# A layer chain on eight cores: the dummy TensorE products at the gates and joins taken out

## The diff under test

```diff
-            step("Q", 0), slots("f1", 1, 10, 20), step("Q", 1), step("V", 0), step("V", 1), gates_T(1), kept_busy(2)
+            step("Q", 0), slots("f1", 1, 10, 20), step("Q", 1), step("V", 0), step("V", 1), gates_T(1)
             gates_logits(1), step("K", 2), step("K", 3, 0), gates_sums(1), step("K", 3, 1), sub_join(0, 0, 0)
             sub_join(0, 0, 1), step("TK", 2, 0), step("TQ", 0, 0), step("TK", 2, 1), step("TK", 3, 0)
-            sub_join(0, 0, 2), step("KQ", 0, 0), sub_join(0, 0, 3), step("G", 2, 0), step("G", 2, 1), kept_busy(2)
-            masked(2), step("G", 3, 0), kept_busy(2), sub_join(0, 1, 0), masked(3, 0), sub_join(0, 1, 1), kept_busy(2)
-            sub_join(0, 1, 2), sub_join(0, 1, 3), step("G", 3, 1), kept_busy(2), kept_busy(2), masked(3, 1)
-            step("TK", 3, 1), kept_busy(2), join(0, 0, 0), step("TQ", 0, 1), join(0, 0, 1), step("TQ", 1)
+            sub_join(0, 0, 2), step("KQ", 0, 0), sub_join(0, 0, 3), step("G", 2, 0), step("G", 2, 1)
+            masked(2), step("G", 3, 0), sub_join(0, 1, 0), masked(3, 0), sub_join(0, 1, 1)
+            sub_join(0, 1, 2), sub_join(0, 1, 3), step("G", 3, 1), masked(3, 1)
+            step("TK", 3, 1), join(0, 0, 0), step("TQ", 0, 1), join(0, 0, 1), step("TQ", 1)
...
-            sub_join(1, 0, 1), sub_join(1, 0, 2), sub_join(1, 0, 3), kept_busy(2), step("KQ", 2, 0), step("TQ", 3)
+            sub_join(1, 0, 1), sub_join(1, 0, 2), sub_join(1, 0, 3), step("KQ", 2, 0), step("TQ", 3)
...
-            step("V", 3, 0), step("V", 3, 1), join(1, 0, 0), join(1, 0, 1), step("KQ", 2, 1), kept_busy(2)
-            join(1, 1, 0), join(1, 1, 1), kept_busy(2), step("KQ", 3, 0), kept_busy(2), join(1, 2, 0), join(1, 2, 1)
+            step("V", 3, 0), step("V", 3, 1), join(1, 0, 0), join(1, 0, 1), step("KQ", 2, 1)
+            join(1, 1, 0), join(1, 1, 1), step("KQ", 3, 0), join(1, 2, 0), join(1, 2, 1)
```

## The computation

```python
x = x + 0.5 * ffn(layernorm(x))          # 128 -> 512 -> 512 -> 512 -> 128, silu gate, two gelus
x = x + attn(layernorm(x))
x = x + 0.5 * ffn(layernorm(x))

# attn, 8 heads of 128: q, k = l2norm(silu(n @ Wq)), l2norm(silu(n @ Wk)); v = silu(n @ Wv)
# alpha, beta = sigmoid(n @ Wa), sigmoid(n @ Wb); for each token t and head:
S = a_t * (S - (b_t * k_t) (k_t S)) + (b_t * k_t) v_t
o_t = q_t S
# x = x + o @ Wo, then a gelu layer of 512 with its own residual
```

## Baseline

| | |
|---|---|
| median of 3 runs | 213.48 us (212.0 to 213.69) |
| profiled execution | 213.52 us |
| its span on the slowest core, core 2 | 211.4 us (cores 208.8 to 211.4) |
| granted TensorE clock, cores 2 and 3 / the others | 0.987 / 0.999 to 1.000 |
| TensorE (PE) busy | 202.5 us, 96% |
| ScalarE (ACT), VectorE (DVE), GpSimd (POOL) busy | 128.3, 106.4, 69.6 us |
| chain of work that ended last | PE 88%, DMA 4%, ACT 3% |

### Profiler output for the unedited kernel

How to read it: one execution, slowest core, us unless ns; L and a number is a source line. 1 busy time by engine, 2 the same in 40 slices (tenths; PEclk the granted TensorE clock), 3 DMA queues, 4 the chain that set the end, 5 groups by cost and what they waited for, 6 DMA issues and landing times.

```text
span 211.4 us, 5339 instructions; the slowest of 8 cores (208.8 to 211.4 us)
## 1 busy us (share of the span) xinstructions
PE 202.5 (96%) x2148; PEld 176.5 (83%) x2148; DVE 106.4 (50%) x320; ACT 128.3 (61%) x256; POOL 69.6 (33%) x123
## 2 busy tenths in 40 slices
PE   7999998999999899999999999999999999996994
PEld 7978975869874386999889988698999999986994
DVE  1515258622557695378488483472446455035320
ACT  2355559999977977897665344584433555543541
POOL 4202835600058300059387000447920143012200
PEclk9999999999999999999999889999999999999999
DMA  4989600000000000000000000000000000000000
GB/s 106 270 232 282 233 0 2 2 0 3 3 2 0 0 3 5 3 3 3 0 2 0 3 0 6 3 3 0 3 0 2 3 0 3 0 0 0 3 25 25
DMA packets 3527, 6.51 MB, mean 31 GB/s; under 512 B 560, under 2 KB 2352, under 8 KB 3248
## 3 DMA queue, kind: packets, MB, share of 16 engines
q1 hardware_dynamic: 3088, 6.04, 9.5%
q10 hardware_dynamic: 416, 0.14, 0.3%
HBM read 5.92 MB, written 0.26 MB: 29 GB/s over the span
## 4 chain that ended last, share of the span: by engine, by line
PE 88%; DMA 4%; ACT 3%; issue 1%; DVE 1%; SPq 1%; POOL 0%; DVEq 0%
PE bank L1117 10%; PE bank L1142 7%; PE bank L1063 7%; PE bank L1019 6%; PE bank L1021 6%; PE bank L1020 6%; DMA h<-in_h 4%; PE bank L1267 4%; PE bank L1258 4%; PE bank L1225 4%; PE bank L1140 4%; PE bank L1072 3%; PE bank L1170 3%; PE bank L1306 3%; PE bank L1248 3%; PE bank L1234 3%
## 5 line engine op out<-in xcount | busy, mean ns | idle before, releaser
L792 ACT ACT_TABLE_LOAD x20 | 25.7, 1283 | 2.2 <-issue 1.8
L1117 PE MATMUL bank<-wqkv,nT 128*128 128x512 f32 x48 | 23.7, 613 | 0.7 <-ACT KT L922 0.7
L380 POOL TENSOR_TENSOR V<-V,vs 128x1024 f32<-128x1024 f32 x4 | 7.6, 1901 | 38.5 <-ACT vs L866 21.4
L1019 PE MATMUL bank<-l_hi,h_hi 128*128 128x256 f32 x64 | 18.4, 288 | 1.1 <-POOL l_lo L422 1.1
L1020 PE MATMUL bank<-l_lo,h_hi 128*128 128x256 f32 x64 | 17.9, 280 | 0.0
L1021 PE MATMUL bank<-l_hi,h_lo 128*128 128x256 f32 x64 | 17.8, 279 | 0.0
L403 POOL TENSOR_TENSOR P<-A,T 128x15 f32<-128x15 f32 (+7 forms) x30 | 8.1, 271 | 24.5 <-DVE A L664 22.1
L1063 PE MATMUL bank<-V,h 128*128 128x256 f32 x64 | 14.1, 381 | 0.3 <-DMA h<-in_h 0.3
L1117 PEld LDWEIGHTS bank<-wqkv,nT 128*128 128x128 f32 x48 | 8.1, 191 | 7.3 <-issue 3.6
L415 POOL TENSOR_TENSOR h_lo<-h,h_hi 128x512 fp32r<-128x512 f32 x8 | 10.0, 1277 | 12.3 <-ACT h_hi L963 11.3
L1063 PEld LDWEIGHTS bank<-V,h 128*128 128x128 f32 x64 | 12.1, 190 | 2.3 <-DMA h<-in_h 0.7
(11 more groups left out here) (208 smaller groups left out, 545.4 us busy)
## 6 DMA issues: line engine op xcount, KB each, us to landing
h<-in_h SPq DMA_DIRECT2D x2, 1024.0 KB, 10.2
wqkv<-in_wqkv SPq DMA_DIRECT2D x3, 512.0 KB, 14.8
w<-in_w SPq DMA_DIRECT2D x3, 256.0 KB, 5.9
wo<-in_wo SPq DMA_DIRECT2D x1, 512.0 KB, 16.6
wm<-in_wm SPq DMA_DIRECT2D x2, 256.0 KB, 15.6
out_x<-xin SPq DMA_DIRECT2D x2, 128.0 KB, 2.1
xin<-in_x SPq DMA_DIRECT2D x1, 128.0 KB, 2.9
xin<-in_x ACTq DMA_DIRECT2D x1, 128.0 KB, 3.2
```

The lines of the kernel that those rows point to most:

```text
L792: act.add_instruction(mybir.InstLoadActFuncSet(name=nc.get_next_instruction_name(), act_func_set_id=tables[f]))
L1019: pe.matmul(out, w_hi, x_hi, start=start, stop=False)
L1117: pe.matmul(out[:, :], nT[:, C * c:C * c + C], wqkv[:, x, 512 * g:512 * g + 512], start=True, stop=True).then_inc(FULL[kind], 1)
```

## Expected

TensorE was taken to bound the kernel where the change acts: 213.5 - 1.7 (first group) - 1.4 (second group) = 210.4 us, taken as 210.8 because semaphores and further waits should take a little back; range 208.6 to 214.8 us.

## Measured

Run time stayed within half a per cent, up by 0.5%.

| | before | after |
|---|---|---|
| median of 30 runs | 213.37 us (211.71 to 216.25) | 214.32 us (212.19 to 216.6) |
| ratio after / before | | 1.005 (1.0027 to 1.0073) |
| span by core, profiled execution | 208.8 to 211.4 us | 209.2 to 214.2 us |
| granted clock by core, profiled execution | 0.987 to 1.000 | 0.955 to 0.982 |
| TensorE idle, slowest core (span minus busy) | 8.9 us | 12.1 us |

The kernel became 0.5% slower, although 22 products were taken out. About 6 us of TensorE's work were taken out, and yet its busy time on the slowest core hardly fell (202.5 to 202.1 us).

What follows compares the result with a forecast made beforehand.

Steps and rivals of the forecast that it cites:

- a pair which covers a wait costs nothing and the others cost their length: Gates and joins: each pair priced by what would hold TensorE in its place; pairs filling a wait save 0.
- 1.7 us for the first group: Gates and first joins: about 0.95 us by the last G step, 0.2 from the double pair, 0.54 before the first join.
- 1.4 us for the second: Second joins: four pairs take 2.3 us, three pure cost; the last leaves a wait of some 0.8 us, net 1.4.
- the waits laid open, each under 1 us, would leave the clock alone: Gates and second joins: opened waits under 1 us; waits of 0.5 us did not lower the 2.4 GHz clock before.
- the work behind the gates would move along with TensorE: Both stretches: ScalarE and VectorE wait for TensorE, so they move along and the 1.7 and 1.4 us come off.
- The other way: 78 to 87 us and second joins: clock could fall to 1.2 GHz, about 216 us; slower by over 1% 0.18.
- 8 us of work at half the clock: 78 to 87 us and second joins: 8 us or so of TensorE work at half clock would cost more than the pairs.

## Afterwards

### Why the prediction was wrong

**The forecast was faster by 1.3%, 210.8 us; the kernel became 0.5% slower, 214.32 us, inside the stated range and on the other side of no change, ratio 1.005 (1.0027 to 1.0073).** The main cause is TensorE's granted clock. With the seven dummy pairs at the gates and first joins out (the first group; the second group are the four at the second joins), it falls from 2.4 to 1.2 GHz at 80 to 83 us on about four cores in five and stays there for 7 to 14 us, until 89 to 94 us. In the changed kernel a core that keeps the clock takes 206.4 us (53 spans) and the others 210.5 us (203 spans), and the kernel ends with its slowest core.

How the runs show that the clock, and not another cost of the first group, is the cause: which pairs are kept decides whether it falls, and the time goes with it. The table has the time from the start of the G step of chunk 2 (at about 78 us) to the first products of the delta rule, in TensorE's order, by core in the profiled execution of each kernel, and how many core spans of all executions lost the clock.

| pairs in the kernel | clock held | clock fell | spans that lost it |
|---|---|---|---|
| all eleven | 23.9 us, 8 cores | | |
| none | | 24.7 to 27.9 us, 8 cores | 203 of 256 |
| first group only | 23.9 us, 8 cores | | 0 of 48 |
| second group only | 22.3 us, 3 cores | 25.1 to 27.8 us, 5 cores | 41 of 48 |
| three at 67, 79, 81 us | 22.6 us, 8 cores | | 0 of 26 |
| four from 82.7 us on | 23.6 us, 4 cores | 24.9 to 27.9 us, 4 cores | 27 of 40 |
| two at 67 and 79 us | 22.3 us, 1 core | 25.2 to 26.8 us, 7 cores | 15 of 32 |
| two at 79 and 81 us | 22.6 us, 8 cores | | 0 of 48 |

All kernels that had the pair at 81 us kept the clock on every core that can be read, and all that lacked it lost it on some or most. That pair costs 0.3 us (22.3 to 22.6 us in the table). The fall costs a core 4 us of span with no pairs in (210.5 against 206.4 us) and up to 6 us with the second group only (213.5 us on its largest group of fallen cores, against 207.8 us). With the pairs at 79 and 81 us in and the other nine out, cores at full clock took 207.45 us, against 209.8 us for the kernel with all eleven on the same chip.

The steps of the prediction:

- **That a pair which covers a wait costs nothing and the others cost their length: right, on a core whose clock holds.** The sum was 1.7 us for the first group and 1.4 us for the second, 3.1 together. Cores at full clock measured about 3 us: 206.4 against 208.8 to 210.1 us before. With the first group alone out the time in the table fell by 1.6 us (23.9 to 22.3) and the spans by 1.5 us. The second was sized somewhat too high: alone it gave 0.8 to 0.95 us of span, and 1.0 us between the same two points of TensorE's order.
- **That the waits laid open, each under 1 us, would leave the clock alone: wrong, and this is the step that failed.** They were as short as forecast (0.66, 0.45, 0.30 and 0.69 us at the gates), but the clock read 0.50 to 0.51 from 82 to 91 us. The argument was that waits of 0.5 us had not lowered it before; the one in this stretch stands at 73 us. One wait that does no harm behind full-width products says nothing on several in a stretch where many of the products left are 32 wide or 32 deep. The prediction called that stretch mostly 32-wide: before the change, products 32 wide take about 2.1 us of TensorE's order from 78 to 87 us, and products 32 deep another 1.5 us.
- **That the work behind the gates would move along with TensorE: right only while the clock holds.** With the first group alone out, the first products of the delta rule came 1.6 us earlier after the G step on a core that held. In the low stretch of the changed kernel a step of eight transposing records takes 1.97 us in place of 1.09, and they come 3.8 us later after the G step than before (27.72 against 23.91 us).
- **The other way was named in the prediction** (clock at 1.2 GHz between 78 and 87 us and at the second joins, 216 us, 0.18 for slower by over 1%). It came true at the gates alone: the clock at the second joins is 1.00 in every trace, and removing those pairs alone lost it on no core of 48. The 216 us were 1.7 us too many, and their sum does not come out: 8 us of work at half the clock are 8 us more, which on top of 210.4 us would be 218.4. Measured, the fall stretched the way from the G step to the delta rule by 5.4 us (27.72 us on the slowest core, against 22.33 us on a core that held with the first group out).

The Trainium skill, "TensorE: Matmul & The Clock Gate", section "A second HAM failure mode: psum-queue depth-cycling", says that in another kernel an engine which idled briefly and often between groups of products swung between the two levels. The trace agrees as to short waits, 0.50 from 82 to 91 us after 0.45 and 0.30 us, but it has one fall and no swing, and one core fell after a single such wait.

What stays open: whether the short waits or the narrow products around 81 us tip it, since no run changed one with the other held; and whether the pair at 81 us does it by itself, since every kernel that had it also had the pair at 79 us. That cores of one execution differ is shown, with the same products and the same waits; why one falls and its neighbour doesn't is not.

### What to carry to other kernels

Price a dummy product twice: by the wait that it covers, and by the granted clock of the stretch behind it. Before taking such products out, look for the stretches where what is left is narrow products with waits between, and take them out a few at a time with the clock row read on every core: here nine of eleven pairs could go, for 2.3 us a core, and one of the two that stayed costs 0.3 us and prevents a loss of about 4. Where several cores each fall by chance, the time is that of the unlucky one, so read spans by core and clock rather than one trace.

### What the runs showed of the hardware

- The clock fell with no wait longer than 0.7 us anywhere near, and on one core of the kernel with the pairs at 67 and 79 us in, with a single wait of 0.30 us between 74 us and the fall at 82 us.
- Cores with the same products and the same waits part ways: in one execution of the kernel with the first group out, core 1 stayed at 1.000 (207.7 us) while core 3 went down to a mean of 0.976 (213.4 us), both with waits of 0.46, 0.30 and 0.69 us.
- A second slowdown, to 0.81, is of another kind: in the experiments it came at 148 us with TensorE busy nearly all the time (55.19 us of 57), lasted to the end, and cost a core about 9 us. It took cores in neighbouring pairs: in one execution of the kernel with the pairs at 79 and 81 us in, cores 2 and 3 took 216.5 and 216.7 us at a mean of 0.94 and the other six 206.9 to 207.9 us at 1.000. The Trainium skill, "TensorE: Matmul & The Clock Gate", section "Seeing it yourself", describes a peak-current limiter to 13/16 of the clock; the 0.81 agrees, while that section has it on a whole die, and here the measurement, two cores of four, decides.
